# Normalisation chain by log and exp, base tile 3 loaded and multiplied in other places, two mask products ahead of an evacuation

**Profile.** One profiled execution on the slowest core, in us unless ns is written; L12 is line 12 of the kernel. 1 busy time (PEld: TensorE's weight loads), 2 busy tenths in 40 slices (PEclk: granted clock), 3 DMA queues, 4 the chain that ended last, 5 costly groups with the idle time before them and its releaser, 6 DMA issues.

```text
span 1889.0 us, 27444 instructions; the slowest of 8 cores (1878.3 to 1889.0 us)
## 1 busy us (share of the span) xinstructions
PE 1837.9 (97%) x8956; PEld 827.3 (44%) x8956; DVE 1253.4 (66%) x2033; ACT 286.3 (15%) x324; POOL 390.9 (21%) x345
## 2 busy tenths in 40 slices
PE   4898999999999999999999999999999999999998
PEld 1333444444444444444444444444444444444443
DVE  3467666676766676676667676667667666767664
ACT  2445200111111111111111111111111111111110
POOL 3331322121122121121122112211212112211221
PEclk8999999999999999999999999999999999999999
DMA  9992776444555444454544455544445554445540
GB/s 145 150 177 64 194 235 201 146 134 140 161 161 163 148 145 134 151 160 159 164 143 133 142 163 159 165 149 143 137 148 161 158 160 149 135 136 166 158 155 34
DMA packets 102956, 284.61 MB, mean 151 GB/s; under 512 B 11808, under 2 KB 11936, under 8 KB 102816
## 3 DMA queue, kind: packets, MB, share of 16 engines
q1 hardware_dynamic: 53136, 193.22, 33.4%
q10 hardware_dynamic: 37440, 67.36, 11.1%
q0 software_dynamic: 12240, 22.29, 8.0%
HBM read 271.55 MB, written 33.55 MB: 162 GB/s over the span
## 4 chain that ended last, share of the span: by engine, by line
PE 91%; DMA 7%; issue 1%; DVE 1%; POOL 0%; ACT 0%; POOLq 0%; DVEq 0%; ACTq 0%
PE pb L507 46%; PE pb L517 41%; DMA xn<-xa 5%; DMA wbuf<-wbp 2%; PE pb L406 1%; PE pb L419 1%; DMA out<-xres 1%; PE pb L465 1%; PE pb L430 0%; ACT xres L1095 0%; POOL lbp L1213 0%; PE pb L485 0%; POOL xres L1183 0%; PE pb L495 0%; PE pb L444 0%
## 5 line engine op out<-in xcount | busy, mean ns | idle before, releaser
L507 PE MATMUL pb<-xn,wbuf 128*128 128x512 bf16 x4096 | 893.2, 379 | 2.2 <-DVE wbuf L742 2.2
L517 PE MATMUL pb<-xn,wbuf 128*128 128x512 bf16 x3584 | 781.4, 379 | 0.0
L507 PEld LDWEIGHTS pb<-xn,wbuf 128*128 128x128 bf16 x4096 | 398.4, 98 | 479.5 <-issue 5.3
L517 PEld LDWEIGHTS pb<-xn,wbuf 128*128 128x128 bf16 x3584 | 346.1, 98 | 416.1 <-issue 6.3
L1183 POOL TENSOR_TENSOR xres<-xres,gbuf 128x512 f32<-128x512 f32 x128 | 191.1, 1493 | 738.8 <-DVE gbuf L881 738.8
L664 DVE TENSOR_TENSOR sb<-wbuf 128x512 f32<-128x512 bf16 x224 | 209.5, 935 | 154.1 <-ACT wbuf L1087 113.5
L1177 POOL TENSOR_TENSOR gbuf<-gbuf,rbc 128x512 f32<-128x512 f32 x128 | 152.1, 1190 | 659.8 <-ACT gbuf L1108 659.7
L1108 ACT ACTIVATE gbuf<-gbuf,cf_sb 128x512 f32<-128x512 f32 x128 | 91.9, 721 | 858.3 <-DVE gbuf L867 848.5
L1087 ACT CAST wbuf<-stage 128x1024 bf16<-128x1024 f32 x112 | 116.3, 1041 | 595.4 <-issue 564.5
L742 DVE TENSOR_TENSOR wbuf<-stage,texp 128x1024 bf16<-128x1024 f32 x128 | 158.7, 1244 | 0.6 <-DVE texp L724 0.5
L667 DVE TENSOR_TENSOR sb<-sb 128x256 f32<-128x256 f32 x224 | 142.6, 637 | 24.0 <-DVE sb L664 0.9
(11 more groups left out here) (112 smaller groups left out, 407.7 us busy)
## 6 DMA issues: line engine op xcount, KB each, us to landing
stage<-mkp SPq DMA_DIRECT2D x128, 512.0 KB, 4.4
stage<-wp SPq DMA_DIRECT2D x128, 512.0 KB, 4.4
stage<-wbp SPq DMA_DIRECT2D x112, 512.0 KB, 4.8
xres<-xa ACTq DMA_DIRECT2D x128, 256.0 KB, 3.1
out<-xres ACTq DMA_DIRECT2D x128, 256.0 KB, 2.2
xn<-xa POOLq DMA_DIRECT2D x64, 256.0 KB, 9.2
wbuf<-wbp POOLq DMA_DIRECT2D x12, 256.0 KB, 10.5
stage<-wbp POOLq DMA_DIRECT2D x4, 256.0 KB, 11.1
```

Of the source, the lines that this page charges most:

```text
L507: mm = eng.matmul(bank("s", i, t)[:], w[:, kc * 128:(kc + 1) * 128], xq(t, kc), start=kc == 0, stop=kc == NK - 1)
L517: mm = eng.matmul(bank("y", i, t)[:], w[:, kc * 128:(kc + 1) * 128], xq(t, kc), start=False, stop=kc == NK - 1)
```

**Timings so far.**

- time, median of 3 runs (lowest, highest): 1889.73 us (1887.99, 1890.68)
- profiled execution: its own time; span of the slowest core: 1890.6 us; 1889.0 us
- spans of the 8 cores: 1878.3 to 1889.0 us
- TensorE busy: 1837.9 us (97%)
- VectorE, GpSimd, ScalarE busy: 66%, 21%, 15%
- DMA share from 60 to 120 us; from 140 to 160 us: 1.06; 0.49
- last wait of TensorE for an x transfer ends at: 85.9 us
- one load of a ScalarE function table: 1.28 us

**Computes.**

```python
xn = (x - mean(x)) / sqrt(var(x) + 1e-5)            # x: 16384 tokens x 4096 features
s  = xn @ (W * blockmask).T                          # 32x32 blocks, 4096x4096
y  = xn @ W_base.T + b_base
z  = einsum('bth,erh->bter', xn, A[active])          # 4 experts, rank 8
al = softmax(log(prior + 1e-12) + xn @ router_W[active].T + router_b)
y += einsum('bteo,bte->bto', einsum('bter,eor->bteo', z, B[active]) * 2, al)
out = x + s * silu(y)
```

**Modification.** 1/std was the square root on ScalarE and then the reciprocal on VectorE; now both steps are on ScalarE, as exp(-0.5 ln(var + eps)). VectorE takes the router's logits ahead of the evacuation of the mean, and the evacuation of 1/std behind the softmax; the diagonal of 1/std has a buffer of its own. The chain's products on TensorE stand one pair sooner from 1/std on. Two quarters of base tile 3 are loaded in token tile 0 and two at pairs 1 and 3 of tile 1; its 32 products for token tile 0 end at pair 6 of tile 1, and those for tiles 1 to 3 begin at the end of their own tile. On VectorE the products 2 and 3 of the second mask stand ahead of the evacuation of `y(2, 3)`.

```diff
                     bank_free(eng, "y", 3, t)
-                    if t == 0:
-                        eng.wait_ge(ws_d, NI)
                 if t == 0 and kc % 8 == 0:
...
             eng.wait_ge(fin_d, NF * t + 8)
-            eng.matmul(misc[:], ones_b, dg, start=True, stop=True).then_inc(bc_mm, 1)
+            eng.matmul(misc[:], ones_b, dgm, start=True, stop=True).then_inc(bc_mm, 1)
 
         def bcast_rstd(t):
-            eng.wait_ge(fin_d, NF * t + 11)
-            eng.matmul(misc[:], ones_b, dg, start=True, stop=True).then_inc(bc_mm, 1)
+            eng.wait_ge(fin_d, NF * t + 14)
+            eng.matmul(misc[:], ones_b, dgr, start=True, stop=True).then_inc(bc_mm, 1)
 
         def zw_rows(t):
-            eng.wait_ge(fin_d, NF * t + 20)
+            eng.wait_ge(fin_d, NF * t + 19)
             for c in range(4):
...
         for t in range(1, NT):
-            done = 0
             for j in range(NP):
                 if t == 1 and j == 0:
                     eng.wait_ge(lz_d, 9)
                     eng.wait_ge(as_d, 1)
+                    eng.wait_ge(ws_d, NI)
                 y_pair(t, j)
-                more = max(0, (j - 3) * NK // 12) if t == 1 else 2 * j + 2
-                if more > done:
-                    y3_chunks(t - 1, done, more)
-                    done = more
+                if t == 1:
+                    if j < 7:
+                        y3_chunks(0, (0, 8, 12, 16, 20, 24, 28)[j], (8, 12, 16, 20, 24, 28, 32)[j])
+                elif j < 6:
+                    y3_chunks(t - 1, 20 + 2 * j, 22 + 2 * j)
                 if j == 0:
...
                     bcast_mean(t - 1)
-                if j == 6:
+                if j == 5:
                     bcast_rstd(t - 1)
-                if j == 8:
+                if j == 7:
                     zw_rows(t - 1)
+                if j == 9:
+                    lora_start(t - 1)
+                    lora(3, t - 1, False).then_inc(y_cl, 1)
                 if j == 10:
-                    lora_start(t - 1)
                     if t == 1:
-                        for q in (1, 2, 3):
-                            cast_done(eng, "wb", 3, q)
                         tile_sum(misc[:, 256:257], wb3, 0, NK)
                     if t == 3:
                         mask_sum(0)
+                if j >= 11 and t < 3:
+                    y3_chunks(t, 4 * (j - 11), 4 * (j - 10))
+                if j >= 12 and t == 3:
+                    y3_chunks(t, 4 * (j - 12), 4 * (j - 11))
                 if j == 12:
...
                     sq_sum(t, 1)
-            lora(3, t - 1, False).then_inc(y_cl, 1)
 
         stat_group(3, 3)
-        y3_chunks(3, 0, 8)
+        y3_chunks(3, 16, 20)
         sq_sum(3, 2)
         sq_sum(3, 3)
-        y3_chunks(3, 8, 16)
+        y3_chunks(3, 20, 28)
         transposes(3)
-        y3_chunks(3, 16, 32)
+        y3_chunks(3, 28, 32)
+        s_chunks(0, 0, 0, 8)
         bcast_mean(3)
-        s_chunks(0, 0, 0, 16)
+        s_chunks(0, 0, 8, 16)
         bcast_rstd(3)
         s_chunks(0, 0, 16, 32)
+        zw_rows(3)
         bank_free(eng, "s", 0, 2)
-        tile_sum(pb[6][:, 0:1], s_tile(0), 0, NK)
-        zw_rows(3)
+        tile_sum(bank("s", 0, 2)[:, 0:1], s_tile(0), 0, NK)
         s_chunks(0, 1, 0, 12)
...
             eng.tensor_tensor(v3, T[:, :, 0:36], t3, ALU.add).then_inc(fin_d, 1)
-            eng.tensor_tensor(dg3, rows(ident_b, 128), over(nm[:], 128), ALU.mult
+            eng.tensor_tensor(dgm3, rows(ident_b, 128), over(nm[:], 128), ALU.mult
                               ).then_inc(fin_d, 1)
 
         def fin_rstd(t):
             b = NF * t
+            eng.wait_ge(fin_a, 3 * t + 2)
+            eng.wait_ge(fin_d, b + 7)
+            eng.tensor_tensor(lr3, v3[:, :, 32:36], over(rv[:], 4), ALU.mult).then_inc(fin_d, 1)
+            eng.wait_ge(fin_d, b + 9)
+            eng.tensor_tensor(lg3, lr3, rows(ce[:], 4), ALU.add).then_inc(fin_d, 1)
+            eng.wait_ge(fin_d, b + 10)
+            eng.tensor_reduce(one(mx[:]), lg3, AX.X, ALU.max).then_inc(fin_d, 1)
+            eng.wait_ge(fin_d, b + 11)
+            eng.tensor_tensor(dd3, lg3, over(mx[:], 4), ALU.subtract).then_inc(fin_d, 1)
+            eng.tensor_tensor(dgr3, rows(ident_b, 128), over(rv[:], 128), ALU.mult
+                              ).then_inc(fin_d, 1)
+
+        def mean_evac(t):
             eng.wait_ge(bc_mm, 2 * t + 1)
             eng.tensor_copy(mbc[:, col(t)], misc[:]).then_inc(fin_d, 1)
-            eng.wait_ge(fin_a, 2 * t + 1)
-            eng.reciprocal(rv[:], sd[:]).then_inc(fin_d, 1)
-            eng.wait_ge(fin_d, b + 10)
-            eng.tensor_tensor(dg3, rows(ident_b, 128), over(rv[:], 128), ALU.mult
-                              ).then_inc(fin_d, 1)
-
-        def fin_logits(t):
-            b = NF * t
-            eng.tensor_tensor(lr3, v3[:, :, 32:36], over(rv[:], 4), ALU.mult).then_inc(fin_d, 1)
-            eng.wait_ge(fin_d, b + 12)
-            eng.tensor_tensor(lg3, lr3, rows(ce[:], 4), ALU.add).then_inc(fin_d, 1)
-            eng.wait_ge(fin_d, b + 13)
-            eng.tensor_reduce(one(mx[:]), lg3, AX.X, ALU.max).then_inc(fin_d, 1)
-            eng.wait_ge(fin_d, b + 14)
-            eng.tensor_tensor(dd3, lg3, over(mx[:], 4), ALU.subtract).then_inc(fin_d, 1)
 
         def fin_alpha(t):
             b = NF * t
-            eng.wait_ge(bc_mm, 2 * t + 2)
-            eng.tensor_copy(rbc[:, col(t)], misc[:]).then_inc(fin_d, 1)
-            eng.wait_ge(fin_a, 2 * t + 2)
+            eng.wait_ge(fin_a, 3 * t + 3)
             eng.tensor_reduce(one(ss[:]), ex3, AX.X, ALU.add).then_inc(fin_d, 1)
-            eng.wait_ge(fin_d, b + 17)
+            eng.wait_ge(fin_d, b + 15)
             eng.reciprocal(rc[:], ss[:]).then_inc(fin_d, 1)
-            eng.wait_ge(fin_d, b + 18)
+            eng.wait_ge(fin_d, b + 16)
             eng.scalar_tensor_tensor(al3, ex3, SCALING, over(rc[:], 4), ALU.mult, ALU.mult
                                      ).then_inc(fin_d, 1)
-            eng.wait_ge(fin_d, b + 19)
+            eng.wait_ge(fin_d, b + 17)
             eng.tensor_tensor(
                 zwt.rearrange("p (c e r) -> p c e r", e=4, r=8),
                 v3[:, :, 0:32].rearrange("p c (e r) -> p c e r", r=8),
                 al.rearrange("p (c e one) -> p c e one", e=4, one=1).to_broadcast([128, 4, 4, 8]),
                 ALU.mult).then_inc(fin_d, 1)
+
+        def rstd_evac(t):
+            eng.wait_ge(bc_mm, 2 * t + 2)
+            eng.tensor_copy(rbc[:, col(t)], misc[:]).then_inc(fin_d, 1)
 
...
                 add_squares(t, j)
-                if j == 0 and t > 1:
-                    y_evac(3, t - 2)
                 if j == 1:
                     fin_stat(t - 1)
                 if j == 2:
                     if t == 1:
                         eng.wait_ge(init_c, 32)
                     fin_mean(t - 1)
+                if j == 3:
+                    fin_rstd(t - 1)
                 if j == 4:
-                    fin_rstd(t - 1)
-                    fin_logits(t - 1)
-                if j == 6:
+                    mean_evac(t - 1)
                     fin_alpha(t - 1)
-                if j == 8:
+                if j == 5:
+                    rstd_evac(t - 1)
+                if j == 7:
                     fin_zw(t - 1)
                 if j == 10 and t == 1:
                     sums_evac(3, misc[:, 256:257], wbs[:, 3:4])
                 if j == 10 and t == 3:
                     texp_evac(0)
-                if 10 <= j <= 12:
-                    y_evac(j - 10, t - 1)
+                if 9 <= j <= 11 or j == 13 and t < 3:
+                    y_evac(3 if j == 13 else j - 9, t - 1)
                 if t == 2 and j in (12, 14):
...
         fin_stat(3)
+        wm_mult(0, 2)
         fin_mean(3)
-        wm_mult(0, 2)
         fin_rstd(3)
-        fin_logits(3)
         wm_mult(0, 3)
+        mean_evac(3)
         fin_alpha(3)
+        rstd_evac(3)
         fin_zw(3)
-        sums_evac(sum_s(0), pb[6][:, 0:1], wms[:, 0:1])
+        sums_evac(sum_s(0), bank("s", 0, 2)[:, 0:1], wms[:, 0:1])
         s_evac(0, 0)
...
         s_evac(0, 2)
-        y_evac(2, 3)
         wm_mult(1, 2)
         wm_mult(1, 3)
+        y_evac(2, 3)
         s_evac(0, 3)
...
 
-        def fin_sqrt(t):
+        def fin_root(t):
             eng.wait_ge(fin_d, NF * t + 5)
-            eng.activation(sd[:], var[:], AF.Sqrt).then_inc(fin_a, 1)
+            eng.activation(lnv[:], var[:], AF.Ln).then_inc(fin_a, 1)
+            eng.wait_ge(fin_a, 3 * t + 1)
+            eng.activation(rv[:], lnv[:], AF.Exp, scale=-0.5).then_inc(fin_a, 1)
 
         def fin_exp(t):
-            eng.wait_ge(fin_d, NF * t + 15)
+            eng.wait_ge(fin_d, NF * t + 12)
             eng.activation(ex, dd, AF.Exp).then_inc(fin_a, 1)
...
                 square(t, j)
-                if j == 2:
-                    fin_sqrt(t - 1)
+                if j == 3:
+                    fin_root(t - 1)
                 if j == 4:
```

(29 more changed lines are left out.)

**After the run.** About level: a run takes 0.36% less time than it did.

The changed kernel takes 1881.53 us (median of 12 runs; the kernel before took 1889.97 us beside it, also 12 runs). The ratio is 0.9964 with a 95% interval of 0.9947 to 0.9980, so it is faster by 0.36%, 6.8 us by the ratio and 8.4 us by the medians. Some runs were disturbed by a lower clock on one die, and the ratio and all times from here on leave them out; without them the medians are 1889.7 and 1881.3 us, also 8.4 us apart. For the changed kernel nine of ten such runs took 1880.5 to 1882.7 us, and one 1897.0 us.

A forecast was written before the change was run, and what follows sets the result against it. After about 240 us TensorE's unbroken products bound the kernel, so only its earlier idle time could shrink: 10.5 + 4.8 - 1.5 = 13.8 us off 1889.7 gives 1876 us, range 1870 to 1884.

The forecast's parts named there:

- the waits of the LoRA rows in token tiles 2 and 3: TensorE's 7.7 us wait behind VectorE at L459 shrinks; with the second mask's wait and lowered clock this part gives 10.5 us.
- less 3 us left over: Chain from variance to LoRA rows: 3 us of wait stays, mostly at the LoRA products, as results are asked for sooner.
- Products of base tile 3 put into the waits for x: Transfer-bound part: 22 products for token tile 0 move into waits for xn, at 0.22 us each, gaining 4.8 us.
- less 1.5 us: Token tile 0: two weight quarters moved ahead make the statistics some 3.5 us later, so 1.5 us is taken off.
- The second mask's products ahead of the evacuation: Second mask's first product group: its 2.2 us wait and clock loss go entirely, by overtaking an evacuation idling 4.26 us.
- The step that failed: Chain of tile 3: two mask reductions still stand in it; only the 3 us left mostly at the LoRA products was allowed.
- The way named to the other side: Later statistics and earlier chain products cause waits and clock falls in all three tiles, ending at 1895 us; slower: chance 0.03.

**Why the prediction missed the size of the gain.**

The main cause of the measured gain is the new chain of mean, 1/std and router weights: its order, the separate buffer for the diagonal of 1/std, its products one x pair sooner, and logarithm and exponential. Taken over alone, without the moves of base tile 3 and of the second mask's products, it made the kernel 12.4 us faster (1876.9 us against 1889.3 us). The whole change gained only 8.4 us (1881.3 us), as it also put the first mask's third product ahead of tile 3's means and the fourth ahead of the mean's evacuation; with both behind that evacuation and nothing else undone the changed kernel took 1876.8 to 1878.1 us, some 4 us less. Only the two functions were tried apart from the rest of the chain; which of its other parts carries how much stays open.

Stages are given below as the mean of those four cores, one of each pair, that end later and so set the time, each from one execution.

- **The forecast removed the waits of the LoRA rows in token tiles 2 and 3 (7.7 us and the lowered clock behind them), less 3 us left over: held, and too low by 3.0 us.** From the transposes of token tile 1 to those of tile 3 the changed kernel gained 5.5 and 4.2 us, 9.7 us in all; the new chain alone gained 10.2 us there. In the forecast's total these waits count 6.7 us (its 10.5 us less 3.8 us for the second mask; its own terms, 14 less 3, give 11 and not 10.5). What was left was not at the LoRA products (0.3 us), where it was expected, but at the spreading of 1/std (1.6 us).
- **Logarithm and exponential.** ScalarE's table loads fell from ten between 70 and 210 us (on the slowest core) to three. The Trainium skill, "ScalarE: Activation LUTs", "Table sets: the hidden batching unit", states that logarithm and exponential share one set and need one load together. The traces agree: in tile 3's chain one load of 1.28 us stands ahead of the logarithm and none between it and either exponential. But with the square root and the reciprocal put back into the new order the kernel took 1882.5 us, so only about 1 us hangs on the functions.
- **Products of base tile 3 put into the waits for x (4.8 us, less 1.5 us): about half of it, and lost again later.** Up to the transposes of token tile 1 the changed kernel gained 2.9 us for the work done, near the 3.3 forecast, but the new chain alone gained 1.4 us there too, which leaves 1.5 us for the moves (this stretch varies by up to 1 us from one execution to another). And the products moved forward are missing as filling later. Against the new chain alone, and with the mask products out of the way, the stretch from tile 2's transposes to tile 3's takes 0.7 us more and the one from there to the second mask's sum 2.6 us more for the same work, so the moves gained nothing in the end: 1876.8 to 1878.1 us with them, 1876.3 to 1877.9 us with the chain alone. The forecast did not ask where the filling would be missed. Fetching the two quarters in token tile 1 instead of 0 changed nothing (1881.1 us).
- **The second mask's products ahead of the evacuation (2.2 us of wait and 1.6 us of clock): mis-sized.** The price was read from the slowest core alone; the other seven waited 0.2 to 0.8 us there. From the second mask's sum on the later cores gained 1.8 us, but not through this move: with it undone in the changed kernel the stage up to the third mask's sum took 25.08 us instead of 25.03, and with the chain alone, without the move, the rest of the kernel was also 1.5 us shorter than before.
- **The step that failed: the chain of tile 3, after the last x pair, for which the forecast had no loss.** There 5.5 us were lost on the later cores for the same work. Of these 2.9 us go with the two mask products in the chain: with both behind the mean's evacuation the stretch from tile 3's transposes to the second mask's sum fell from 30.64 to 27.79 us (it varies by up to 1 us between executions). The other 2.6 us are the 12 products of base tile 3 that are no longer there as filling: TensorE still waited 1.0, 0.8 and 0.4 us in that stretch, and it took as long as before with less to do. The forecast passed over both.
- **How the two mask products cost time.** The third product was moved ahead of the means. Its weight quarter can be loaded only when the first product has freed its buffer; the load was issued at 184.7 us and its product began at 190.0. VectorE stood 3.66 us, TensorE 3.5 us at the mean and 1.7 us at 1/std, where it waited for nothing before. The same product put ahead of the means in the kernel before, with all the filling in place, made the stretch 3.0 us longer, though the time itself showed no clear change (1892.4 against 1890.8 us). With the means alone put ahead of that product in the changed kernel the wait moved to 1/std, 4.1 to 4.5 us on the three cores where the quarter came late and 2.1 us on the others, and the time was 1880.7 us. With both products behind the diagonal of 1/std no core waited for a quarter, and yet TensorE waited 3.3 us at 1/std (1880.5 us): the product that spreads 1/std writes the bank that holds the spread mean, and it was VectorE's evacuation of the mean, behind the two products, that came last.
- **The sum.** The forecast added 6.7 us for the LoRA rows, 3.8 for the second mask and 3.3 for base tile 3, 13.8 in all. The same terms in the spans of the later cores are 9.7, 1.8 and 2.9 us, less 5.5 us lost at tile 3's last chain: 8.9 us, and 8.4 us by the medians. The range of 1870 to 1884 us held the time, partly by luck: the term for the LoRA rows was 3.0 us too low and made up for half of the loss that was left out. The way named to the other side, new waits in all three tiles, came true in one of them.

**What to carry to other kernels.**

When an instruction is moved ahead of a chain on an engine that works in order, find out when its own input can arrive at the earliest: here a load that could be issued only when a buffer fell free, 5 us before its use. A chain ends not where its last value is computed but where the last shared buffer is given back; where nothing else fills TensorE's time, what is put "behind the chain" belongs behind that. And work moved forward into one wait is missing as filling at the next, so count it at both places.

**What the runs showed of the hardware.**

The clock behind a wait of TensorE did not follow from the length of the wait. Both stretches below belong to a wait of about 3.4 us, the first beginning 0.6 us before its end and the second 0.5 us. First the changed kernel, then the one with both mask products behind the diagonal of 1/std but ahead of the mean's evacuation (stretch, its length, busy times of TensorE, its weight loads, VectorE, ScalarE and GpSimd, granted clock, DMA share, GB/s):

```profile
193.00:201.00 8.00, 5.71 (x26) 2.52 (x26) 5.53 (x13) 5.41 (x10) 3.00 (x3) 1.00 0.69 194
```

```profile
194.00:201.00 7.00, 6.53 (x18) 2.39 (x18) 1.65 (x6) 2.56 (x4) 5.23 (x5) 0.56 0.66 238
```

In the first the clock stays at the full 2.4 GHz after 3.48 us of wait; in the second it is at 0.56 of it after 3.31 us, mostly at the lower level of 1.2 GHz, and sixteen products take 6.21 us instead of 3.61. The second kernel shows the same within one execution. All its cores waited 3.3 us at this place, and the sixteen products behind took from 3.61 us (core 3) to 6.28 us (core 7):

```profile
194.35 0.38 PE L452 MATMUL pb<-sb,cb_sb 128*128 128x512 bf16 x1 [3.32 <-DVE ss L834]
194.56 3.61 PE L505 MATMUL pb<-xn,wbuf 128*128 128x512 bf16 x16
```

```profile
188.61 0.59 PE L452 MATMUL pb<-sb,cb_sb 128*128 128x512 bf16 x1 [3.32 <-DVE ss L834]
188.99 6.28 PE L505 MATMUL pb<-xn,wbuf 128*128 128x512 bf16 x16
```

The price of such a wait here was therefore the wait alone or the wait and 1.2 to 2.7 us. Shorter waits were not safe either: with both mask products behind the mean's evacuation, waits of 1.05 and 0.76 us left the sixteen products at 3.61 us on seven cores and brought them to 5.30 us on one. The Trainium skill, "TensorE: Matmul & The Clock Gate", "Part 1: The HAM clock gate", states that the array's clock is gated by how busy it has been, and that the moment of the switch varies from run to run of one kernel; the spread over the cores agrees with that.

The cores come in pairs that do not run alike. In the changed kernel's profiled run the spans were, for cores 0/1, 2/3, 4/5 and 6/7, 1879.1/1869.9, 1868.9/1879.2, 1872.2/1876.7 and 1878.5/1871.3 us, and which core of a pair is late changes from run to run; in a few runs both cores of a pair end within 2 us. In this run the difference of 4.5 to 10.3 us is there at the transposes of token tile 0 already (75.6 against 69.0 us in the first pair), while both take their x and weights from memory. The Trainium skill, "HBM Reference", "Specifications (TRN2)", states that two cores of a pair share the bandwidth of their memory; that the split comes in pairs agrees with it, why one of the two gets ahead no run here shows. From the third mask's sum to the end all cores take 1637.0 us, to 0.1 us.
